# Mixture of experts behind attention: low parts of the weights on VectorE, 22 + 10 shared tiles around 2 x 39 sorted blocks

## What was changed

Three things. The low part of each expert's weights moves from GpSimd to VectorE, in three instructions of 128x512 each, one behind the low part of each of three routing tiles (the eighth expert's after the logits). Six shared tiles move from behind the sorted blocks to in front of them: 22 in front, 10 behind. A half has 39 blocks in place of 40 (32 full ones and at most 7 that rounding adds), and the clearing DMAs take 13 blocks each in place of 8.

```diff
-NBLK = 40
+NBLK = 39
...
-            EACH = 8
+            EACH = 13
...
-        SHARED0, SPARSE0, SPARSE1, SHARED1 = 0, NT, NT + NBLK, NT + 2 * NBLK
+        FRONT = NT + 6
+        SHARED0, SPARSE0, SPARSE1, SHARED1 = 0, FRONT, FRONT + NBLK, FRONT + 2 * NBLK
...
         def tile_of(n):
-            return n if n < SPARSE0 else (n - SHARED1 + NT if n >= SHARED1 else None)
+            return n if n < SPARSE0 else (n - SHARED1 + FRONT if n >= SHARED1 else None)
...
         def shared_before(n):
-            return min(n, NT) + max(n - SHARED1, 0)
+            return min(n, FRONT) + max(n - SHARED1, 0)
...
-            for e in range(NE):
-                pool.wait_ge(S["whi"], e + 2)
-                nc.gpsimd.tensor_tensor(wx[1][:, e, :, :], staged(e + 1), wx[0][:, e, :, :].bitcast(F32),
-                                        ALU.subtract).then_inc(S["wlo"], 1)
...
+            def weights_lo(i, third):
+
+                rows = slice(KD * third, KD * third + KD)
+                dve.wait_ge(S["whi"], i + 1)
+                x = v.tensor_tensor(wx[1][:, i - 1, rows, :], staged(i)[:, rows, :], wx[0][:, i - 1, rows, :].bitcast(F32),
+                                    ALU.subtract)
+                if third == 2:
+                    x.then_inc(S["wlo"], 1)
...
                 x_lo(t)
+                if t >= 4 and t % 4 < 3:
+                    weights_lo(t // 4, t % 4)
             x_lo(TT)
             logits()
+            for third in range(3):
+                weights_lo(NE, third)
```

## The computation

```python
nx = _rmsnorm(X, g2)
xf = nx.reshape(-1, d)
logits = xf @ Wr.T + expert_bias
rw = jax.nn.softmax(logits, axis=-1)
topw, topi = jax.lax.top_k(rw, TOP_K)          # TOP_K = 2 of 8 experts
topw = jax.nn.softmax(topw, axis=-1)
...
shared = _swiglu(xf, sW1, sW2, sW3)
h = jax.nn.silu(jnp.einsum('td,efd->etf', xf, eW1)) * jnp.einsum('td,efd->etf', xf, eW3)
eo = jnp.einsum('etf,edf->etd', h, eW2)
specialist = jnp.einsum('te,etd->td', combine, eo)
moe_out = (shared + specialist).reshape(B, S, d)
return X + moe_out
```

## Baseline

| what | us |
|---|---|
| time, median of 3 runs (lowest to highest) | 2185.31 (2183.66 to 2187.37) |
| the profiled execution: its time, its span | 2184.34, 2182.5 |
| experts' stage: first instruction, first expert item on TensorE, end | 1765.2, 1839.3, 2182.5 |
| routing: from one tile's transposes (L1940) to the next, four in a row | 1.63, 3.13, 1.62, 1.62 |
| an item on TensorE at full clock, shared in front; sorted | 2.56; 2.54 |
| a shared item near the end, once `weigh` and `close` have begun | 3.16 |
| first scatter issued; last shared item in front done on TensorE | 1862.26; 1888.05 |
| last `close` on VectorE begins (L1873) | 2178.73 |

### Its profile

The page is one execution under the profiler, slowest core; times in us unless marked ns, Lnnn a source line. Parts: engine busy times, 40 slices in busy tenths (PEclk is TensorE's granted clock), DMA queues, the critical chain, the costliest instruction groups (busy, mean ns, idle before and its releaser), DMA issues. The chain is left out here.

```text
span 2182.5 us, 46637 instructions
## 1 busy us (share of the span) xinstructions
PE 1993.0 (91%) x13983; PEld 1732.2 (79%) x13983; DVE 1658.4 (76%) x4149; ACT 1436.0 (66%) x3594; POOL 894.2 (41%) x1609
## 2 busy tenths in 40 slices
PE   5999999999999974799999998999999968599997
PEld 4788888888888863588888887788888867488885
DVE  6787888878788755788888876888888857444668
ACT  3777777777777753588878874787888733245452
POOL 3434444444444320145454530444544423650506
PEclk8999999999999986899999999999999966899998
DMA  4001010000100008000000000000000021243635
GB/s 159 1 21 35 6 36 16 26 25 21 35 6 26 16 11 286 32 1 0 0 0 0 0 0 1 1 0 0 0 0 0 0 80 58 88 164 111 206 119 167
DMA packets 66378, 95.68 MB, mean 44 GB/s; under 512 B 7472, under 2 KB 56496, under 8 KB 66096
## 3 DMA queue, kind: packets, MB, share of 16 engines
q1 hardware_dynamic: 60080, 76.97, 10.9%
q0 software_dynamic: 6144, 16.79, 2.4%
HBM read 51.00 MB, written 38.54 MB: 41 GB/s over the span
## 5 line engine op out<-in xcount | busy, mean ns | idle before, releaser
L371 POOL TENSOR_SCALAR wa_prob<-wa_prob,wa_rinv 128x192 f32<-128x192 f32 x512 | 236.9, 478 | 419.4 <-DVE wa_rinv L555 419.2
L1104 ACT CAST la_pThi<-la_b_t 128x512 fp32r<-128x512 f32 x512 | 292.3, 588 | 141.1 <-PE la_b_t L1420 133.7
L1175 DVE TENSOR_TENSOR la_pTlo<-la_b_t,la_pThi 128x512 fp32r<-128x512 f32 x520 | 347.1, 685 | 43.3 <-ACT la_pThi L1104 40.4
L1043 POOL TENSOR_SCALAR la_prob<-la_prob,la_rinv,la_level 128x1024 f32<-128x1024 f32 x256 | 304.8, 1201 | 80.0 <-DVE la_rinv L1286 80.0
L1277 DVE TENSOR_REDUCE la_nmax<-la_b_s 128x1 f32<-128x1024 f32 x256 | 311.5, 1218 | 23.9 <-PE la_b_s L1409 23.9
L1420 PE MATMUL la_b_t<-la_ident,la_prob 128*128 128x128 f32 x2048 | 304.5, 277 | 11.1 <-DVE la_pTlo L1175 4.7
L1117 ACT ACTIVATE la_prob<-la_b_s,la_nmax 128x1024 f32<-128x1024 f32 x256 | 288.0, 1125 | 8.3 <-DVE la_nmax L1277 5.4
L1420 PEld LDWEIGHTS la_b_t<-la_ident,la_prob 128*128 128x128 f32 x2048 | 236.1, 142 | 63.9 <-DVE la_pTlo L1175 36.6
L1429 PE MATMUL la_b_o<-la_pThi,la_v_st 128*128 128x256 f32 x1024 | 271.3, 298 | 0.0
L1429 PE MATMUL la_b_o<-la_pTlo,la_v_st 128*128 128x256 f32 x1024 | 255.7, 283 | 0.0
L446 ACT ACTIVATE wa_prob<-wa_prob,wa_nmax 128x192 f32<-128x192 f32 x512 | 229.3, 452 | 9.5 <-DVE wa_nmax L547 7.2
(11 more groups left out here) (330 smaller groups left out, 5291.7 us busy)
## 6 DMA issues: line engine op xcount, KB each, us to landing
x_sorted<-la_zeros SPq DMA_DIRECT2D x10, 1024.0 KB, 11.7
ex_arena<-x_sorted SPq DMA_DIRECT2D x80, 128.0 KB, 2.5
y_sorted<-ex_arena SPq DMA_DIRECT2D x80, 128.0 KB, 2.0
ex_arena<-in_experts SPq DMA_DIRECT2D x9, 768.0 KB, 4.3
wa_xa<-in_x SPq DMA_DIRECT2D x8, 512.0 KB, 4.3
wa_v_st<-wa_v_st SPq DMA_DIRECT2D x16, 256.0 KB, 2.9
wa_xr<-in_x SPq DMA_DIRECT2D x8, 512.0 KB, 3.6
x_scratch<-wa_xr SPq DMA_DIRECT2D x8, 512.0 KB, 2.6
```

Of the source, the lines that this page charges most:

```text
L371: x = nc.gpsimd.tensor_scalar(p, p, rinv[:, r, hd:hd + 1], 1.0, ALU.mult, ALU.mult)
L1043: nc.gpsimd.tensor_scalar(p, p, rinv[:, h:h + 1], level[:, h, j:j + 1], ALU.mult, ALU.mult).then_inc(S["pn"], 1)
L1104: nc.scalar.copy(pT[0][:, 4 * j:4 * j + 4, h % 2, :], b_t[j % 2][:].rearrange("p (k n) -> p k n", k=4)).then_inc(S["thi"], 1)
L1175: return nc.vector.tensor_tensor(out, psum, hi.bitcast(F32), ALU.subtract)
```

## Timing with the edit

New time over old: 0.9917, so faster.

| | before | changed |
|---|---|---|
| time, median (lowest to highest) | 2187.03 us (2183.66 to 2195.71), 6 runs | 2167.99 us (2164.68 to 2172.05), 6 runs |
| ratio, 95% interval | | 0.9917 (0.9904 to 0.9930) |
| profiled execution: time, span | 2184.34, 2182.5 | 2172.05, 2170.3 |

The two medians are 19.0 us apart; the ratio makes it 18.1 us of 2185.3, and its interval 15.3 to 21.0. The profiled execution of the changed kernel is the slowest of its six, and that of the kernel before lies under its median, so the traces show less than that: 12.2 us in the span. Unchanged stages ahead of the experts took back 2.3 (the first routing tile began at 1775.13 before and at 1777.43 after; over the eight traces of this study that start lies between 1771.2 and 1778.1). Stage lengths are therefore compared from that start on.

What follows compares the result with a forecast made beforehand. It took TensorE to pace the routing, held up by GpSimd's low parts, the scatter to hold the first sorted block and the gather the tail. 11.5 + 2 + 5.1 + 3 = 21.6 us saved gave 2164 us, within 2157 and 2173.

Steps and rivals of the forecast that it cites:

- The routing, forecast 10.5 us: Routing: seven hold-ups of TensorE, 1.5 us each, behind GpSimd's low parts go, saving 10.5 us.
- 1 us more forecast at the logits: At the logits, about 1 us more is saved, making 11.5 us with the routing.
- That the thirds fit: Routing: a third takes VectorE about 0.6 us; with normalisation and low part 1.5 us, within TensorE's 1.62 us per tile.
- What is behind moves forward with the routing: Behind the routing: everything, the scatter too, moves up by 11.5 us.
- The shorter idle time should keep the clock up: First sorted block: six shared tiles fill its 21.3 us wait to about 6, saving some 2 of 2.8 us.
- Two blocks fewer, 5.1 us: Sorted blocks: two blocks fewer save 5.1 us.
- The tail, 3 us: Tail: the gather can't start before the last block is stored and stays; six tiles fewer gain only about 3 us.

## Review

### Why the prediction was right, and where it was off

The forecast was 2164 us, within 2157 and 2173, and 21.6 us gained; measured were 2168 us and 18.1 us (15.3 to 21.0), repeated with 18.6. The main cause of the outcome is the one it named: low parts made on GpSimd had held up VectorE, and through it TensorE, on the path to the scatter. Moving them to VectorE alone made the kernel 8.1 us faster, the largest single part.

**The routing, forecast 10.5 us: 10.7.** Once in four tiles, GpSimd's subtraction (3.47 us) ran beside VectorE's normalisation, which took 3.19 us in place of 0.48, and TensorE's interval grew from 1.62 to 3.13 us. With the low parts on VectorE every interval is 1.62, and the stage takes 53.5 us in place of 64.2, in each of the four kernels that have this part, and 64.2 in the others. With this part alone the kernel was 8.1 us faster (ratio 0.9963; 5.5 to 10.7), nearly half of the whole. Of the 1 us more forecast at the logits 0.5 came: from the end of the routing to the scatter it took 22.4 us in place of 22.9, but 23.4 with the low parts alone. The slow normalisation started 0.56 us after GpSimd's instruction and ended 0.28 us after it (1786.00 against 1785.72), as if it had stood still till then; a low part of VectorE that began beside the same GpSimd instruction, with one of its inputs in PSUM, kept to 0.42 us. The Trainium skill, "SBUF — State Buffer", "Who interferes with whom", has a rule for it: a VectorE instruction with two SBUF inputs contends with a GpSimd instruction that reads SBUF, over a pair of ports that is locked exclusively, and one with at most one SBUF input, outside the modes that use both ports, doesn't. The trace agrees in both, with these numbers.

**That the thirds fit: yes, by less than forecast.** A third of 128x512 takes 0.68 us, not the 0.6 that a third of 1.76 us suggests. With 0.48 and 0.42 us for the normalisation and low part of a tile that is 1.58 us of 1.62, where the forecast had 1.5, and TensorE's records show no gap. The Trainium skill, "VectorE: DVE Perf Modes", in its section on the fixed extra latency per instruction, gives (N + 151) / 0.96 ns for a float32 tensor_tensor addition of N columns, with 691 ns for 512; an estimate from it for 1536 columns is 1757 ns. For the subtractions here the trace has 681 ns and 1.76 us. The page would have sized this term better than the division by three.

**What is behind moves forward with the routing: right.** The scatter follows the routing, and the first sorted block follows the scatter: with the low parts alone it came 7.8 us earlier, with 23.7 us of waiting ahead of it. That the wait there is set by the scatter and not by TensorE's work was the step on which most depended: six tiles moved into it, with nothing else changed, cut the idle time from 21.3 to 7.5 us and gave 0.0 us (ratio 0.9999, 0.9991 to 1.0008).

**"The shorter idle time should keep the clock up", 2 us: wrong, 0.0.** The wait was cut to 8.1 us (6.5 in a second trace), and the granted clock fell to 0.50 (1.2 GHz) in it as before; the first block took 5.4 us, against 5.3 before. Only with 25 tiles in front in place of 22, and 1.0 us of waiting, did the clock stay at 1.00 (2.4 GHz) and the block take 3.4 us. The 2 us were the right price of the clock but not to be had with this wait.

**Two blocks fewer, 5.1 us: 3.9, not told apart from it.** Alone, this part gave 3.9 us (2.0 to 6.1). In the traces the sorted blocks took 198.0 and 197.2 us in place of 201.1. From the second block to the last there are 76 intervals in the changed kernel and 78 in the one before; at 2.543 us each they should have taken 193.3 and 198.4, so the changed kernel's two traces hold 4.7 and 3.9 us of delays and that of the kernel before 2.7. The largest one in the first of them: a store of a finished tile, issued by SyncE at 2043.9, took 4.9 us to land, the load of a sorted block stood behind it in SyncE's order and went out at 2049.2, and TensorE waited 0.8 us for it and 1.0 us more at the next products. Behind these waits the granted clock fell to 0.50 for some 3 us, in this trace alone; the two intervals there took 4.85 and 3.09 us, 2.9 us too long together, and I estimate 1.1 of these 2.9 as the price of the clock (2.9 less 0.8 and 1.0).

**The tail, 3 us: 2.5 and 2.1, with another end than forecast.** The gather holds the gain of six tiles (15 us of TensorE's work) down, as forecast: from its first issue to its last it took 41.4 us before and 40.9 after. The other 2 us came behind it: the end followed the last issue by 12.1 us before and by 10.1 after. But the last tiles don't close when they are gathered. They wait for their residual, which SyncE loads only after the store ahead of it has landed: 2.56 us a tile, and some 0.76 us of waiting at each close (0.7 to 1.5 us in the second trace), where none of the last six waited before. No run took this round away, so what it costs in the end isn't measured.

**The scatter, not in the sum.** From its first issue to the first block it took 47.0 us before, 46.3 with the blocks alone, and 47.6 to 49.8 us in the other six traces; in each of those, two or three of the first 31 intervals between issues were 1.8 to 3.0 us in place of 1.3. The kernel before had one of 2.1. They fall at like places: seven of the eight traces have one 6 to 13 us behind the first issue, and four have one at 27 to 30 us. What causes them stays open, and single traces can't say whether the change has a part in it.

**Where the missing 3.5 us are.** From the first routing tile on, the two traces of the changed kernel are 14.5 and 16.4 us shorter than that of the kernel before, 7.1 and 5.2 less than the forecast. Of that 2 us are the clock, in both traces; 0.5 the logits; 2.0 and 1.2 the blocks; 0.5 and 0.9 the tail; 2.2 and 0.7 the scatter, which the forecast didn't have. The times of several runs show 18.1 and 18.6 us, more than these single executions, so the sizes of the smaller terms are not settled. The clock is the one term of which nothing came.

**What the six tiles are worth stays open.** Alone they gave 0.0 us (plus or minus 1.6). Low parts and blocks without them gave 12.5 us, near the sum of 8.1 and 3.9, and the whole change beside it 18.6: 5.5 us for the tiles (6.1, plus or minus 3.4, by the means). The stage from the gather to the end shortened by 2 to 3 us each time. The forecast gave them 3 us there and 2 us at the clock.

### What to carry to other kernels

Work put on an idle engine isn't free when a busy engine's instruction beside it stretches from 0.48 to 3.19 us: look at the minimum and maximum of one line, not only at its mean, and move the work to the busy engine if it fits in pieces between that engine's instructions. Before filling a wait with work, ask what ends the wait and what ends the kernel: 14 us of idle time filled gave nothing measurable alone, since a scatter ended the wait and a gather with its stores and loads ended the kernel.

### What the runs showed of the hardware

With the thirds, TensorE is busy for 20.00 of 20 us by the records, its matmuls being transposes and products of 8 columns, and the granted clock stays at 0.50 (1.2 GHz) for the whole routing of 53 us; between 1836 and 1846, in the stage behind it, it is at 0.99. So the stalls of the routing weren't the reason of the low clock there: without them it was as low. Idle times of 6.5 us and more ahead of the first sorted block cost the clock in all seven traces that had them, and one of 1.0 us, with one of 0.5 us behind it, didn't. That doesn't make a wait of 1 us safe: among the sorted blocks of the changed kernel's first trace, 0.8 and 1.0 us of idling, 0.4 us apart, were followed by 0.50 for some 3 us; with the blocks alone 1.2 and 0.4 us, 0.4 us apart, were not.
